# First loop of a two-layer attention and feed-forward kernel: bias of the early feed-forward on TensorE, one query spectrum for two sequences, other work moved between engines

## What was changed

The query spectrum of a tile is made once, with the real and imaginary parts of its two sequences side by side; the key's is made straight and turned. So a tile has one query projection for both, and the two halves of the product are joined by two accumulating matmuls per tile. The bias enters PSUM as a matmul: GpSimd builds, for each tile, a diagonal matrix of one over the row's dequantising scale, and TensorE multiplies it with b1 into the same bank; ScalarE applies GELU straight from PSUM, with the row's scale as its factor. GpSimd normalises the rows, and ScalarE copies the correlations out of PSUM. The turned rows use another bank, and the orders of the pieces on VectorE, ScalarE and TensorE change. Cut to its core:

```diff
 # constants: C_DQ 128 columns (was 256), C_DK 256, C_INV two matrices of 128 columns (was one of 64)
-    inv = np.concatenate([a, b, -n, n], 0) / SEQ
+    inv, inv_turned = np.concatenate([a, b], 0) / SEQ, np.concatenate([n, -n], 0) / SEQ
...
-        spec = [sb(f"a_spec{n}", [P, GT, 4, P]) for n in range(2)]
+        spec = [sb(f"a_spec{n}", [P, GT, 3, P]) for n in range(2)]
-        hb = [sb(f"b_hb{n}", [P, FF]) for n in range(2)]
+        inv = sb("b_inverse", [P, GT])
+        diag = sb("b_diagonal", [P, GT, P])
-        QT = CV[:].bitcast(BF16)
+        QT = KK[:].bitcast(BF16)
...
 # GpSimd
-                pool.tensor_tensor(rstd[:], rstd[:], s.mhalf[:, 0:GT], ALU.pow).then_inc(ma["rstd"], 1)
+                pool.tensor_tensor(rstd[:], rstd[:], s.mhalf[:, 0:GT], ALU.pow)
+                wait(pool, ma["spec"], 4 * (g - 1))
+                pool.tensor_tensor(xn[k][:], s.xg(g), rep(mva[:, :, 0], 2, D), ALU.subtract)
+                pool.drain()
+                pool.tensor_tensor(xn[k][:], xn[k][:], rep(rstd[:], 2, D), ALU.mult).then_inc(ma["xn"], 1)
+            def diagonal(g):          # last in GpSimd's step, for group n-2
+                pool.wait_ge(mb["inverse"], g + 1)
+                wait(pool, mb["h"], 4 * g)
+                pool.tensor_tensor(diag[:], rep(s.ident, 1, GT), rep(inv[:], 2, P), ALU.mult).then_inc(mb["diagonal"], 1)
...
 # VectorE
-            def normalise(g, k):
...
-                dve.tensor_copy(corr[:].rearrange("p b l -> p (b l)"), CORR[:]).then_inc(ma["top"], 1)
...
-                    dve.scalar_tensor_tensor(hb[j % 2][:], HB[j % 2][:], deq[k][:, j:j + 1], s.bit_b1[:], ALU.mult, ALU.add).then_inc(mb["hb"], 1)
+            def hidden(g, k, new):
+                for j in range(GT):
+                    if new and j == GT - 1:
+                        dve.wait_ge(ma["top"], new[0] + 1)
+                    dve.wait_ge(mb["gelu"], 4 * g + j + 1)
+                    dve.tensor_reduce(am2[:, j:j + 1], ge[k][:, j, :], AX.X, ALU.max, apply_absolute_value=True).then_inc(mb["amax2"], 1)
+            def invert(g, k):
+                dve.wait_ge(mb["scale"], g + 1)
+                dve.reciprocal(inv[:], deq[k][:]).then_inc(mb["inverse"], 1)
 # order of a step: weigh, prepare, product 0, quantise_hidden, product 1, stats, quantise, invert,
 #                  hidden, choose, add_out, add_mixed
...
 # ScalarE
-                act.activation(ge[k][:, j, :], hb[j % 2][:], ACT.Gelu).then_inc(mb["gelu"], 1)
+                act.activation(ge[k][:, j, :], HB[j % 2][:], ACT.Gelu, scale=deq[k][:, j:j + 1]).then_inc(mb["gelu"], 1)
...
+                    act.wait_ge(ma["corr"], g + 1)
+                    wait(act, ma["ev"], g)
+                    act.activation(corr[:].rearrange("p b l -> p (b l)"), CORR[:], ACT.Copy).then_inc(ma["top"], 1)
 # order of a step: exponential, qt copy, 4 spectrum copies, kk 0, gelu 0, gelu 1, square 0, kk 1, square 1,
 #                  rows copy, ct copy, gelu 2, square 2, q2t 0, gelu 3, correlation copy, q2t 1, square 3,
 #                  expert weights, mixed copy, vt copy
...
 # TensorE
-                    pe.matmul(SP_B[j % 2][:, 0:256], xn[k][:, j, :], s.dft_q, start=True, stop=True)
+                    pe.matmul(SP_B[j % 2][:, 0:P], xn[k][:, j, :], s.dft_q, start=True, stop=True)
...
+                for j in range(GT):      # project(h): queries only for h == 0
+                    if h == 0:
+                        pe.wait_ge(ma["spec_copied"], 4 * g + j + 1)
+                        pe.matmul(QQ[:, P * j:P * j + P], spec[k][:, j, 0, :], wq, start=True, stop=True)
+                    last = pe.matmul(KK[:, P * j:P * j + P], spec[k][:, j, 1 + h, :], wk, start=True, stop=True)
...
-                for b in range(NSEQ):
-                    last = pe.matmul(CORR[:, 64 * b:64 * b + 64], prod[k][:, b, :], s.dft_inv, start=True, stop=True)
+                for j in range(GT):
+                    pe.matmul(CORR[:, P * j:P * j + P], prod[k][:, j, :], s.dft_inv, start=True, stop=False)
+                    last = pe.matmul(CORR[:, P * j:P * j + P], prod[k][:, GT + j, :], s.dft_inv_turned, start=False, stop=True)
...
-                pe.matmul(HB[j % 2][:], qt[p][:, P * j:P * j + P], s.bit_w1[:], start=True, stop=True).then_inc(mb["h"], 1)
+                pe.matmul(HB[j % 2][:], qt[p][:, P * j:P * j + P], s.bit_w1[:], start=True, stop=False)
+                if j == 0:
+                    pe.wait_ge(mb["diagonal"], g + 1)
+                pe.matmul(HB[j % 2][:], diag[:, j, :], s.bit_b1[:], start=False, stop=True).then_inc(mb["h"], 1)
 # order of a step: turn_rows, spectrum, project 0, expand 0, expand 1, project 1, spread_rows, turn_context, expand 2,
 #                  turn_hidden 0, expand 3, await_values, correlate, turn_hidden 1, mix_values, contract 0, values,
 #                  contract 1, project_out
```

## The computation

```python
# autocorrelation attention, 16 heads of 8 channels, per sequence
Q = layernorm(x) @ wq;  K = ctx @ wk;  V = ctx @ wv          # (B, H, 8, 64) after transposing
corr = irfft(rfft(Q) * conj(rfft(K)), n=64)                  # along the 64 rows
top_vals, top_idx = top_k(corr, 4);  w = softmax(top_vals)
out = sum_i w[..., i] * V rolled by top_idx[..., i] within the head's 8 channels
x = x + out @ wo
# feed-forward with quantised rows and ternary weights
h = bitlinear(layernorm(x), w1, b1)      # rmsnorm, row scale, round, matmul, dequantise, + b1
x = x + bitlinear(gelu(h), w2, b2)
# layer 1 (attention over ctx, then a mixture of 8 experts) follows; nothing in it changes
```

## Where the time went without the edit

| | |
|---|---|
| median of 3 runs | 1870.49 us |
| lowest, highest | 1856.69, 1872.41 us |
| profiled execution: time, span | 1856.83 us, 1855.0 us |
| busy over the span: TensorE, VectorE, ScalarE, GpSimd | 1494.4, 1505.2, 1259.9, 1043.7 us |
| the first loop's steps with all stages | within about 100 to 450 us of the span |

### Profiler output for the unedited kernel

How to read it: one execution, slowest core, us unless ns; L and a number is a source line. 1 busy time by engine, 2 the same in 40 slices (tenths; PEclk the granted TensorE clock), 3 DMA queues, 4 the chain that set the end, 5 groups by cost and what they waited for, 6 DMA issues and landing times. The chain is left out here.

```text
span 1855.0 us, 53110 instructions
## 1 busy us (share of the span) xinstructions
PE 1494.4 (81%) x17213; PEld 1271.6 (69%) x17213; DVE 1505.2 (81%) x4294; ACT 1259.9 (68%) x3754; POOL 1043.7 (56%) x1385
## 2 busy tenths in 40 slices
PE   4877777775369999989999999999899638899970
PEld 3766666664258888877787778777788527777750
DVE  3688988888679999999998989999998636666657
ACT  1355755655369999888898889888888525555540
POOL 0344444343265667677777777777776545555550
PEclk8988988888589999999999999999999859999985
DMA  4543432210000000000000000000000022222209
GB/s 125 183 160 116 149 137 85 111 69 1 0 15 7 8 6 18 17 14 11 14 14 11 11 14 16 13 13 10 17 11 8 19 59 62 67 70 67 66 28 272
DMA packets 101784, 97.17 MB, mean 52 GB/s; under 512 B 13256, under 2 KB 87276, under 8 KB 101504
## 3 DMA queue, kind: packets, MB, share of 16 engines
q1 hardware_dynamic: 79168, 69.99, 11.8%
q0 software_dynamic: 8640, 16.87, 2.8%
q10 hardware_dynamic: 13824, 8.39, 1.5%
HBM read 39.29 MB, written 56.83 MB: 52 GB/s over the span
## 5 line engine op out<-in xcount | busy, mean ns | idle before, releaser
L914 POOL TENSOR_TENSOR c_p<-c_p,c_rden 128x512 f32<-128x512 f32 x256 | 266.3, 1040 | 184.0 <-DVE c_rden L979 181.9
L1119 ACT ACTIVATE c_p<-bank,c_nmax 128x128 f32<-128x128 f32 x1024 | 361.8, 375 | 3.9 <-DVE c_nmax L965 3.7
L1290 POOL DMA_INDIRECT moe_outputs<-e_y,e_rows x142 | 145.1, 1022 | 149.2 <-DVE e_y L1319 114.8
L1119 ACT ACTIVATION_READ_ACCUMULATOR c_p<-bank,c_nmax 128x1 f32 x1024 | 222.0, 217 | 0.0
L965 DVE TENSOR_REDUCE c_nmax<-bank 128x4 f32<-128x512 f32 x256 | 174.5, 682 | 49.0 <-PE bank L102 45.1
L1358 ACT ACTIVATE e_h<-bank,moe_b 128x256 f32<-128x256 f32 x284 | 121.6, 467 | 109.3 <-PE bank L102 100.6
L100 PE MATMUL bank<-c_kvT,qk_fused 128*128 128x128 f16 x1024 | 190.0, 223 | 1.6 <-ACT c_kvT L1098 1.4
L102 PE MATMUL bank<-c_kvT,qk_fused 128*128 128x128 f16 x1024 | 190.0, 223 | 0.0
L101 PE MATMUL bank<-c_kvT,qk_fused 128*128 128x128 f16 x1024 | 190.0, 223 | 0.0
L1186 PE MATMUL bank<-const,c_p 128*128 128x128 f32 x1024 | 156.9, 276 | 13.1 <-DVE c_pT0rest L990 12.5
L954 POOL DMA_INDIRECT moe_slots<-r_rows,r_pos x128 | 131.0, 1023 | 35.8 <-issue 35.8
(11 more groups left out here) (291 smaller groups left out, 6081.9 us busy)
## 6 DMA issues: line engine op xcount, KB each, us to landing
moe_slots<-slot_fill SPq DMA_DIRECT2D x66, 516.0 KB, 5.3
e_rows<-moe_slots SPq DMA_DIRECT2D x71, 129.0 KB
f_z<-moe_outputs SPq DMA_DIRECT2D x32, 256.0 KB, 4.9
x<-in_x SPq DMA_DIRECT2D x16, 256.0 KB, 3.1
a_ctx<-in_ctx SPq DMA_DIRECT2D x32, 128.0 KB, 3.2
moe_stage<-in_L_ffn_W ACTq DMA_DIRECT2D x16, 256.0 KB, 3.2
c_ctx<-in_ctx SPq DMA_DIRECT2D x128, 32.0 KB, 2.1
out_x<-x ACTq DMA_DIRECT2D x16, 256.0 KB, 4.6
```

What stands on the lines that cost most here:

```text
L914: pool.tensor_tensor(pr[r % 4][:], pr[r % 4][:], rep(rden[r % 4][:], 2, P), ALU.mult).then_inc(m["pn"], 1)
L1119: last = act.activation(pr[r % 4][:, h, :], SB[r % 2][:, P * h:P * h + P], ACT.Exp, bias=nmax[r % 4][:, h:h + 1], accum_out=den[r % 4][:, ...
L1290: pool.indirect_dma_start(s.z, bass.IndirectOffsetOnAxis(ap=xr[t % XBUF][:, h, 2 * D:ROW].bitcast(U32), axis=0), ys[t % YBUF][:, h, :], No ...
```

## Expected

TensorE, at about 22 us busy, was to bound the first loop's step; with small waits 24 us against 25.6, 1.6 us less times sixteen, 26 us, nothing behind the loop changed: 1842 us, range 1814 to 1870.

## Measured

The edit saved 3.8% of the run time.

The changed kernel took 1800.66 us (median of 4 runs, 1795.47 to 1804.57), the kernel before 1863.59 us beside it (1856.07 to 1872.41): a ratio of 0.9621, 95% interval 0.9576 to 0.9667. The profiled execution took 1799.38 us, its span 1797.6 us.

What follows compares the result with a forecast made beforehand.

Steps and rivals of the forecast that it cites:

- about 4.9 us would leave it: First loop, VectorE: evictions, normalisations and correlation copy leave, a small reciprocal comes; about 4.9 us less per step, some 17.5 left.
- TensorE's 3 us wait for VectorE's product: First loop, before the second projection: TensorE waits 17.8 us in six steps; forecast to fall away.
- the bound would pass to TensorE: First loop: TensorE, at about 22 us busy, becomes the engine that bounds the step, forecast at 24 us.
- rise by 2 us per step: First loop, TensorE: four bias matmuls added, half the query work lost; net about 2 us more, to 22 us.
- the term for the bias: First loop, TensorE: four float32 matmuls of 512 columns, 1.1 us each back to back, add 4.4 us per step.
- the saving: First loop, TensorE: half the query projections go, 1.2 us per step, and half the query spectrum's columns, about as much.
- The 2 us put on top of TensorE's busy time for small waits: First loop: smaller waits between engines stay, so TensorE's 22 us becomes a step of 24 us.
- A forecast that followed VectorE alone: First loop: if VectorE's whole 4.9 us per step came back, the time would be about 1795 us.
- The slower side: First loop: bias matmuls make TensorE's order longest, steps wait on spectrum copies; 27 us step, 1893 us; slower: chance 0.11.
- well under the others as forecast: First loop, GpSimd: gets three wide instructions, from 10.3 us busy per step, and stays well under the other engines.

## Looking back

### Why the prediction was wrong

**The main cause.** The change gained 63 us because the steps of the first loop became shorter, and VectorE sets their length: busy for 89% of a step before and 91% after, it lost work and it waited less. The mean step fell from 25.6 to 22.2 us, 51 us over the fifteen intervals between the first and the last step that spread weights. In the full steps between 200 and 350 us, 27.2 us before and 23.4 us after, VectorE's busy time fell by 2.7 us (24.1 to 21.4) and its idle time by 1.1 us (3.1 to 2.0). That VectorE's work sets the step was tested both ways. With the first bias alone put back on VectorE the mean step rose by 1.7 us; with the normalisation and the correlation copy put back it rose by 1.6 us. TensorE's work did not set it: the query spectrum made once, put alone into the kernel before, left the step at 25.8 us and the time at a ratio of 1.0006 (0.9967 to 1.0045). The two rises add up to 3.3 of the 3.4 us, but this does not leave the new orders worth nothing: both runs kept them, and with the bias back on VectorE its idle time was still 1.8 us. The orders alone were not run.

**Right: VectorE ended the step before, and about 4.9 us would leave it.** Four bias evictions of 0.74 us, four normalisations of 0.34 us and a copy of 0.68 us left it and a reciprocal of 0.17 us came: 4.8 us. TensorE's 3 us wait for VectorE's product told as much: with the halved query work alone that wait went, and the step stayed.

**Wrong, the step that failed: that the bound would pass to TensorE, at a busy time of 22 us and a step of 24 us.** The forecast had TensorE rise by 2 us per step. It went from 21.0 to 20.4 us per full step. The bias was priced at 4.4 us, and its group sums to that: 28.5 us for 52 instructions, eight a step. But with the four bias matmuls left out TensorE's busy time fell only from 20.4 to 17.7 us, 2.7 us, and the rest of its work stood 3.3 us below the kernel before, where 2.4 us were forecast. So the term for the bias was too large by 1.7 us and the saving too small by 0.9 us. One term was left out, and it points the other way: the correlating matmuls have twice the columns and went from 2.6 to 3.65 us per step. What made up for it were matmuls of unchanged shape that got shorter: the 64x64 matmuls that mix the values from 296 to 221 ns, the 128x512 bf16 matmuls of the early feed-forward from 539 to 389 ns. Prices were taken from rows at the clock of the kernel before: between 200 and 350 us its mean granted clock was 0.86 (1 is the 2.4 GHz level), with TensorE waiting 3 us in each step for VectorE's product and busy for 77% of the time; in the changed kernel it was 0.95, with TensorE busy for 87%. Without the bias matmuls it was 0.91, and the two correlating groups took 366 and 352 ns in place of 319 and 312: other matmuls got longer as the bias matmuls left, and the 2.7 us are what remains of both. That the clock accounts for all of the difference is argued, not shown. And TensorE was not what ended the step: without the bias matmuls the mean step fell by 0.5 us only. The 2 us put on top of TensorE's busy time for small waits had no row behind them.

**A misreading that the sum carried.** The forecast took busy shares from 300 to 350 us and multiplied them by the mean step of 25.6 us, which includes the short steps in which the pipeline fills. Steps between 200 and 350 us lasted 27.2 us, so VectorE and TensorE were busy for 24.1 and 21.0 us of one and not for 22.2 and 20.0. Two sums are also a little off: 22.2 less 4.9 is 17.3, not 17.5, and 1870.49 less 26 is 1844, not 1842. None of this turns the outcome.

**Wrong by omission: VectorE does not get all of its time back.** A forecast that followed VectorE alone, with all 4.9 us, would have come closer, at its own figure of 1795 us or at about 1785 from 1863.59 us, but partly by luck. VectorE got back 2.7 us of busy time, and 1.1 us of idle time that the forecast did not reckon with. Wide VectorE instructions now meet GpSimd's wide ones, or meet them sooner: the rounding of the hidden rows went from 1.23 to 2.29 us, as GpSimd's 1.26 us addition of the second bias began 0.02 us before it. With that addition left out the rounding took 1.24 us and the mean step fell by 0.8 us. With the first bias back on VectorE the rounding no longer met the addition, but the scaling ahead of it did, and took about 0.8 us more per step. The centring of the rows went from 1.08 to 1.68 us: in one step of the changed kernel it started 1.2 us into GpSimd's 2.3 us spread of the weights, in one step of the kernel before 1.7 us into it, as a product stood between. The SBUF page of the Trainium skill (SBUF — State Buffer, "SBUF: two separate sides") says that GpSimd shares a pair of ports with VectorE instructions that take two inputs from SBUF (against a GpSimd instruction that reads SBUF) or run in a mode that uses two ports, as "an exclusive lock, not a bandwidth split", held for the whole instruction by whichever starts first. The trace agrees in both directions, with the rounding at 2.32 us when it started behind the addition in the changed kernel, and in the kernel before a 128x4 GpSimd instruction at 1.29 us when it started behind the rounding, 0.30 us where it met none. In which mode the rounding ran no row shows.

**What made up for it.** Before, VectorE waited 5.8 us between 200 and 350 us for ScalarE's GELU, about 1.1 us per full step, as it wrote a biased row, waited for the GELU of it and then took the maximum; after, those waits are gone. They were also gone with the bias put back on VectorE in the new order (only "issue" waits, 2.0 us, are left there), and with the new query spectrum alone in the old order 6.0 us of them stayed. So the new order is the likely reason, which no run shows alone. The 3.8 us of a full step are 2.7 us less busy time and 1.1 us less idle time.

**Small misses.** The slower side, a step of 27 us behind the spectrum copies, did not come: ScalarE's copies did hold TensorE's spectra up, for 6.9 us from 200 to 350 us, about 1.1 us a step. GpSimd's busy time rose from 12.3 to 14.2 us per full step, well under the others as forecast, but its instructions still cost VectorE time.

### What to carry to other kernels

When an engine walks a fixed order and is busy for nine tenths of a step, price a change by that engine first; work and waits taken from another engine only move its idle time, as the lone spectra showed (a 3 us wait gone, a 3.4 us wait at the next place). Before passing the bound to a second engine, ask what the new instructions add to its busy time: the bias group summed to 4.4 us per step, and leaving it out freed 2.7. Multiply busy shares by the length of the steps in the same stretch. When work moves from VectorE to GpSimd, count in the wide instructions of the two that will meet, expect a change of order to make another pair meet, and read a change in one loop from that loop's own step, since other parts of a long kernel move by more.

### What was not expected of the hardware

When VectorE's rounding meets a GpSimd instruction, the one that starts second pays: 1.06 us on VectorE when GpSimd's 128x512 addition starts 0.02 us ahead, about 1 us on GpSimd's 128x4 instruction when the rounding starts 0.09 us ahead. Even a VectorE subtraction of 128x32 elements took 406 ns in place of 171, and 0.83 us in a step where it started 0.26 us behind GpSimd's diagonal. TensorE ran four wide bias matmuls more a step and four narrow query projections fewer, the same 17213 instructions in the whole kernel, and was still busy for 0.6 us less per full step, at a granted clock of 0.95 in place of 0.86.
